# The table of tiles computed along the partitions and turned into rows by two small TensorE products

## The diff under test

Before, every partition computes the whole table: `tile_experts` compares the end of each expert with all 44 tile numbers (128x352) and sums, and `tile_plan` compares 21 due times with the 44 numbers (128x924) and sums twice. After, partition p computes the two numbers of tile p alone, in `plan_columns`, by comparing 8 and 21 values with a per-partition scalar (`id_f[:, 0:1]`, which is p + 1). Two TensorE products of these columns with the identity matrix write them as two rows of 44 into PSUM, between `up` and `h_tile` of tile 0, and `plan_rows` copies them as integers into partition 0 of `eid` and `plan`, where the registers are loaded from. `plan_columns` stands where `tile_experts` stood and `plan_rows` where `tile_plan` stood, so `eid` is now ready after the gate of tile 0 instead of before it. On ScalarE the wait for the plan moves behind the high part of h of tile 0.

```diff
--- before.py
+++ after.py
@@ -128,6 +128,7 @@
         sidx = sb("sidx", [P, NCOL], u32)
         eid = sb("eid", [P, NCOL], i32)
         tiles = sb("tiles", [P, 1], i32)
+        plan_col = sb("plan_col", [P, 2])
         tiles_whole = sb("tiles_whole", [P, 1], i32)
         plan = sb("plan", [P, NCOL + 1], i32)
         u0 = sb("u0", [P, 4])
@@ -164,7 +165,6 @@
         cmp8 = pt(NCOL * E)
         ntile, tend, tstart, last = (pt(E) for _ in range(4))
         when = pt(3 * (E - 1))
-        due = wflat[:, 2 * WALL:2 * WALL + NCOL * 3 * (E - 1)]
         plan_f, eid_f = pt(NCOL + 1), pt(NCOL)
 
 
@@ -187,6 +187,7 @@
         rank_ps = PS[:, 6 * 512:6 * 512 + NT * E]
         tot_ps = PS[:, 6 * 512 + 128:6 * 512 + 128 + NT * E]
         table_ps = PS[:, 6 * 512 + 256:6 * 512 + 256 + NCOL]
+        plan_ps = PS[0:1, 7 * 512 + D:7 * 512 + D + 2 * NCOL]
         logit_ps = PS[:, 7 * 512:7 * 512 + NT * E]
         warm_ps = PS[:, 7 * 512 + 256:7 * 512 + 256 + P]
 
@@ -217,6 +218,8 @@
         s_wl = sem("last_row_weights_ready")
         s_fill = sem("x_copied_to_result")
         s_ab = sem("attention_added")
+        s_col = sem("plan_columns_ready")
+        s_row = sem("plan_rows_ready")
         s_eid = sem("tile_experts_ready")
         s_ctl = sem("tile_plan_ready")
         s_zin = sem("gap_ready")
@@ -620,9 +623,9 @@
             act.wait_ge(s_uc[0], 2)
             act.wait_ge(s_uc[1], 1)
             silu(0)
-            act.wait_ge(s_ctl, 1)
             act.wait_ge(s_ht, 1)
             act.activation(hT[:, 0, :], hT_ps, ACT.Copy).then_inc(s_hhi, 1)
+            act.wait_ge(s_ctl, 1)
             split_due(0, 0)
 
             def y_copy(j):
@@ -851,44 +854,36 @@
                                    tile_f.rearrange("p (s a) -> p s a", a=1).to_broadcast([P, 2 * NT, NCOL]), ALU.is_equal))
             step(dve.tensor_tensor(oh, oh.bitcast(fp32), id_f.rearrange("p (s a) -> p s a", a=1)
                                    .to_broadcast([P, 2 * NT, NCOL]), ALU.mult))
-            cols = iota_c[:, 0:NCOL].rearrange("p (c a) -> p c a", a=1)
             n_at = len(AT) - 1
 
-            def tile_experts():
-
-                c8 = cmp8.rearrange("p (c e) -> p c e", e=E)
-
-                step(dve.tensor_tensor(c8, tend.rearrange("p (a e) -> p a e", a=1).to_broadcast([P, NCOL, E]),
-                                       cols.to_broadcast([P, NCOL, E]), ALU.is_le))
-                step(dve.tensor_reduce(eid_f, c8, AX.X, ALU.add))
-                step(dve.tensor_scalar(eid_f, eid_f, float(E - 1), None, ALU.min))
-                step(dve.tensor_copy(eid[:, :], eid_f))
-                step(dve.tensor_scalar(last, tend, -1.0, None, ALU.add))
-                step(dve.tensor_scalar(tiles[:, :], tend[:, E - 1:E], float(SURE), None, ALU.max))
-                step(dve.tensor_scalar(tiles_whole[:, :], tiles[:, :], -1, None, ALU.add))
-                dve.sem_inc(s_eid, 1)
-                dve.memset(plan_f, 0.0)
-
+            def plan_columns():
+
+                here = id_f[:, 0:1]
+                step(dve.tensor_scalar(cmp8[:, 0:E], tend, here, None, ALU.is_lt))
+                dve.tensor_scalar(last, tend, -1.0, None, ALU.add)
+                dve.tensor_scalar(tiles[:, :], tend[:, E - 1:E], float(SURE), None, ALU.max)
                 when3 = when.rearrange("p (a e) -> p a e", a=n_at)
                 for k, at in enumerate(AT[1:]):
                     dve.tensor_scalar(when3[:, k, 1:], tstart[:, 1:E - 1], float(at), None, ALU.add)
-                    ins = dve.tensor_scalar(when3[:, k, 0:1], tstart[:, 0:1], float(at), None, ALU.add)
-                step(ins)
+                    dve.tensor_scalar(when3[:, k, 0:1], tstart[:, 0:1], float(at), None, ALU.add)
+                step(dve.tensor_reduce(eid_f[:, 0:1], cmp8[:, 0:E], AX.X, ALU.add))
+                dve.tensor_scalar(plan_col[:, 0:1], eid_f[:, 0:1], float(E - 1), None, ALU.min)
+                dve.tensor_scalar(tiles_whole[:, :], tiles[:, :], -1, None, ALU.add)
                 step(dve.tensor_tensor(when3, when3, last[:, 0:E - 1].rearrange("p (a e) -> p a e", a=1)
                                        .to_broadcast([P, n_at, E - 1]), ALU.min))
-
-            def tile_plan():
-
-                was = due.rearrange("p (c w) -> p c w", c=NCOL)
-                step(dve.tensor_tensor(was, when.rearrange("p (a w) -> p a w", a=1)
-                                       .to_broadcast([P, NCOL, n_at * (E - 1)]),
-                                       cols.to_broadcast([P, NCOL, n_at * (E - 1)]), ALU.is_le))
-                step(dve.tensor_reduce(plan_f[:, 1:NCOL + 1], was, AX.X, ALU.add))
-
-                step(dve.tensor_reduce(eid_f, was[:, :, 0:E - 1], AX.X, ALU.add))
-                step(dve.tensor_tensor(plan_f[:, 1:NCOL + 1], eid_f, plan_f[:, 1:NCOL + 1], ALU.add))
-                dve.tensor_copy(plan[:, :], plan_f).then_inc(s_ctl, 1)
+                step(dve.tensor_scalar(when, when, here, None, ALU.is_lt))
+                dve.tensor_reduce(plan_f[:, 0:1], when, AX.X, ALU.add)
+                step(dve.tensor_reduce(plan_f[:, 1:2], when[:, 0:E - 1], AX.X, ALU.add))
+                dve.tensor_tensor(plan_col[:, 1:2], plan_f[:, 0:1], plan_f[:, 1:2], ALU.add).then_inc(s_col, 1)
+                dve.memset(plan[0:1, 0:1], 0)
+
+            def plan_rows():
+
+                dve.wait_ge(s_row, 1)
+                dve.tensor_copy(eid[0:1, :], plan_ps[:, 0:NCOL])
+                dve.tensor_copy(plan[0:1, 1:NCOL + 1], plan_ps[:, NCOL:2 * NCOL]).then_inc(s_ctl, 1)
                 dve.wait_ge(s_ctl, 1)
+                dve.sem_inc(s_eid, 1)
 
             for m in range(2 * NT // 4):
                 if m >= 2:
@@ -1077,7 +1072,7 @@
 
             softplus(0)
             softplus(1)
-            tile_experts()
+            plan_columns()
             add_cumsum(0)
             less_l2(0)
             less_l2(1)
@@ -1091,7 +1086,7 @@
                 step(dve.tensor_tensor(u0[:, :].rearrange("p (q b) -> p q b", b=B)[:, :, b], u0t[:, 5, :],
                                        u0t[:, 0, :], ALU.add))
             gate(0)
-            tile_plan()
+            plan_rows()
             h_lo(0)
             add_l3(0)
             softplus(3)
@@ -1333,6 +1328,10 @@
 
             pe.wait_ge(s_kb, 2 * NCH)
             up(0, 0, 0, lambda: pe.wait_ge(s_yr, 4 * NCH))
+            pe.wait_ge(s_col, 1)
+            for n in range(2):
+                ins = pe.matmul(plan_ps[:, n * NCOL:(n + 1) * NCOL], plan_col[:, n:n + 1], ident[:, 0:NCOL], start=True, stop=True)
+            ins.then_inc(s_row, 1)
             pe.wait_ge(s_E, 2)
             h_tile(0)
             pe.wait_ge(s_eid, 1)
```

## The program it belongs to

```python
def _L0_attn_ref(hidden_states, W_z, b_z, W_h, b_h, ln_w, ln_b, h0):
    k = hidden_states @ W_z.T + b_z
    log_z = -softplus(-k)
    log_coeffs = -softplus(k)
    log_tilde_h = _g_log(hidden_states @ W_h.T + b_h)   # log(relu(x)+0.5) or -softplus(-x)
    log_values = concatenate([_g_log(h0) broadcast, log_z + log_tilde_h], axis=1)
    a_star = pad(cumsum(log_coeffs, axis=-1), one row ahead)
    log_h = a_star + cumlogsumexp(log_values - a_star, axis=1)
    log_h = (log_h - log_h.mean()) / std(log_h, ddof=1)
    x = exp(log_h)[:, 1:, :] + hidden_states
    return layernorm(x) * ln_w + ln_b

def _L0_ffn_ref(hidden_states, w_gate, w1, w2, w3):     # 8 experts, top 2, hidden 256, inner 704
    x = hidden_states.reshape(-1, 256)
    routing_weights = softmax(x @ w_gate.T)
    routing_weights, selected_experts = top_k(routing_weights, 2)
    routing_weights = routing_weights / sum(routing_weights)
    out = zeros_like(x)
    for e in range(8):
        expert_weight = sum(routing_weights * (selected_experts == e), axis=-1)
        h = silu(x @ w1[e].T) * (x @ w3[e].T)
        out = out + h @ w2[e].T * expert_weight
    return out

x = hidden_states                                        # (2, 1024, 256), float32
xn = layernorm(x)
return x + _L0_attn_ref(xn, ...) + _L0_ffn_ref(xn, ...)
```

## The kernel as it stood

| | |
|---|---|
| time, median of 3 | 351.83 us (351.74 to 353.42) |
| the profiled execution | 352.66 us, span 350.8 us |
| mean granted clock of TensorE in it | 0.979 |
| PE busy | 323.4 us, 92% of the span |
| PEld busy | 272.7 us, 78% |
| DVE busy | 243.4 us, 69% |
| ACT busy | 229.2 us, 65% |
| POOL busy | 204.4 us, 58% |

### Its profile

The page is one execution under the profiler, slowest core; times in us unless marked ns, Lnnn a source line. Parts: engine busy times, 40 slices in busy tenths (PEclk is TensorE's granted clock), DMA queues, the critical chain, the costliest instruction groups (busy, mean ns, idle before and its releaser), DMA issues.

```text
span 350.8 us, 6683 instructions
## 1 busy us (share of the span) xinstructions
PE 323.4 (92%) x1964; PEld 272.7 (78%) x1964; DVE 243.4 (69%) x430; ACT 229.2 (65%) x365; POOL 204.4 (58%) x137
## 2 busy tenths in 40 slices
PE   8998999898999999899989899999999999999950
PEld 8773474587878889788878788789998997999940
DVE  5488778989996779959889942455498767553410
ACT  2548898564889993899974349963955565443420
POOL 4600004249977763897789927765398458863531
PEclk9999969999999999999999999999999999999995
DMA  7952922005434642345346432544265265456431
GB/s 258 347 215 94 308 87 60 17 0 160 101 98 92 167 97 48 76 101 141 58 87 164 98 56 41 142 105 101 33 157 139 61 77 92 50 90 84 56 49 15
DMA packets 19087, 37.01 MB, mean 105 GB/s; under 512 B 2272, under 2 KB 13536, under 8 KB 19008
## 3 DMA queue, kind: packets, MB, share of 16 engines
q0 software_dynamic: 9168, 11.97, 21.7%
q1 hardware_dynamic: 8496, 22.56, 20.7%
q10 hardware_dynamic: 1376, 1.85, 1.5%
HBM read 27.45 MB, written 11.03 MB: 110 GB/s over the span
## 4 chain that ended last, share of the span: by engine, by line
PE 28%; issue 17%; ACT 15%; DVE 15%; DMA 13%; POOL 6%; POOLq 2%; ACTq 2%; DVEq 0%
PE PS L1301 9%; DMA out<-work,sidx 7%; PE PS L1195 7%; DMA out<-xrow 5%; PE PS L1319 4%; ACT L718 3%; POOL work L390 2%; PE PS L1331 2%; POOL out L406 2%; DVE tmp L976 2%; ACT tmp L608 2%; ACT L710 2%; ACT wbuf L617 2%; DVE hT L971 2%; DVE A L1013 1%
## 5 line engine op out<-in xcount | busy, mean ns | idle before, releaser
L1301 PE MATMUL PS<-wbuf,xT 128*128 128x512 f32 (+1 forms) x648 | 148.0, 382 | 4.4 <-issue 3.5
L1301 PEld LDWEIGHTS PS<-wbuf,xT 128*128 128x128 f32 x648 | 117.2, 188 | 28.3 <-issue 8.7
L425 POOL TENSOR_TENSOR wbuf<-raw,wbuf x28 | 78.7, 2822 | 27.4 <-ACT wbuf L617 26.6
L406 POOL DMA_INDIRECT out<-work,sidx x35 | 62.2, 1778 | 46.9 <-ACT work L634 24.8
L1319 PE MATMUL PS<-wbuf,hT 128*128 128x256 f32 x648 | 86.8, 288 | 0.0
L1319 PEld LDWEIGHTS PS<-wbuf,hT 128*128 128x128 f32 x648 | 79.3, 189 | 1.9 <-issue 1.9
L390 POOL DMA_INDIRECT work<-xn_dram,gidx x39 | 51.2, 1312 | 50.2 <-DVE gidx L907 36.8
L971 DVE TENSOR_TENSOR hT<-PS,hT 128x768 fp32r<-128x768 f32 x36 | 34.2, 950 | 46.1 <-ACT hT L603 45.1
L608 ACT ACTIVATE tmp<-PS 128x512 f32<-128x512 f32 x72 | 31.6, 459 | 38.8 <-PE PS L1301 38.7
L976 DVE TENSOR_TENSOR tmp<-tmp,PS 128x512 f32<-128x512 f32 x72 | 34.9, 515 | 28.8 <-ACT tmp L608 27.9
L1331 PE MATMUL PS<-ident,tmp 128*128 128x128 f32 x216 | 30.2, 276 | 6.1 <-DVE tmp L976 6.0
(11 more groups left out here) (186 smaller groups left out, 367.3 us busy)
## 6 DMA issues: line engine op xcount, KB each, us to landing
raw<-w_main SPq DMA_DIRECT2D x24, 544.0 KB, 4.0
raw<-w_main SPq DMA_DIRECT2D x8, 416.0 KB, 3.5
xn_dram<-xrow SPq DMA_DIRECT2D x4, 516.0 KB, 5.9
out<-xrow POOLq DMA_DIRECT2D x4, 512.0 KB, 6.5
xrow<-x ACTq DMA_DIRECT2D x4, 256.0 KB, 5.8
xrow<-x SPq DMA_DIRECT2D x4, 256.0 KB, 5.2
small_sb<-small ACTq DMA_DIRECT2D x1, 768.0 KB, 8.3
work<-xn_dram,gidx POOLq DMA_INDIRECT x39, 4.1
```

What stands on the lines that cost most here:

```text
L406: pool.indirect_dma_start(out, bass.IndirectOffsetOnAxis(sidx[:, j:j + 1], 0), ysb[:, j % DEEP, :], None, compute_op=ALU.add).then_inc(s_s ...
L425: pool.tensor_tensor(lo, raw[:, ds(part, WP)], hi.bitcast(fp32), ALU.subtract).then_inc(s_w, 1)
L1301: ins = pe.matmul(PS[:, at:at + cols], xT[:, slot, xpart, q * P:(q + 1) * P], wbuf[:, w, wpart, q * 2 * F + at:q * 2 * F + at + cols], sta ...
```

## A guess before measuring

The prediction took TensorE to bound the time where the change acts. From 351.8 us it took 0.9 (tile 2's gate wait of 0.58 and 0.4 of issue) to reach 350.9 us, range 349.2 to 352.6.

## Measured

Run time stayed within half a per cent, down by 0.41%.

The changed kernel takes 350.58 us (median of 21 executions, 348.9 to 353.9) against 352.85 for the kernel before, run beside it (350.88 to 353.74). The ratio is 0.9959, with a 95% interval of 0.994 to 0.9977: about 1.4 us faster. The profiled execution of the changed kernel is not a typical one: it took 353.4 us, one of the five longest of the 21, with a span of 351.6 against 350.8 before, and its mean granted clock is 0.975 against 0.979.

A forecast was written before the change was run, and what follows sets the result against it.

The forecast's parts named there:

- The wait of ScalarE's first high part of h for the plan: ScalarE at tile 0: the copy waits for the plan; some 2.4 us come off ScalarE, almost nothing on TensorE's path.
- The new products are free: TensorE before the gate of tile 0: the two small products fall in a 0.60 us wait and add about nothing.
- the late tile experts: Before tile 1: they come as the transposes end, the register load already takes most of 1.07 us; at most 0.3 lost.
- The weight split comes forward, and tile 2 loses its wait for the gate: GpSimd's two pieces start some 2.5 us earlier; TensorE's 0.58 us wait at tile 2 goes, about 0.9 us gained.
- The wide plan off VectorE: VectorE at tile 0: the wide plan comes off it, with almost nothing of that on TensorE's own path.
- Only tile 2 was priced: The gain counted was tile 2's 0.58 us gate wait and 0.4 of issue behind it, about 0.9 us.
- The other side: Split pieces meet long VectorE operations of later tiles; two more gates late, 1.2 us each: about 354.2 us; slower, chance 0.09.

## Afterwards

### Why the prediction was right, and which of its steps failed

The forecast was 350.9 us, 0.9 below the 351.83 then known; measured were 350.58, and by the ratio 0.9959 the change is worth 1.4 us. Direction, size and range held; that the size did is in part luck, as shown below. A gate is VectorE's product that forms the gated h of a tile, a piece GpSimd's share of the split of a quarter of an expert's weights, and "from tile a to tile b" is the time between the starts of their first products in a profile. The steps:

- **The wait of ScalarE's first high part of h for the plan is not on TensorE's path: right.** With the old table, and only that wait moved behind the high part, the kernel took 352.41 us against 352.51 before.
- **The new products are free, the late tile experts cost at most 0.3 us: nearly right.** The products took 0.32 us in a wait that was there anyway. From tile 0 to tile 1 the kernels with the old table and whole pieces took 6.93 and 6.94 us, those with the new one 7.19 to 7.34, so 0.25 to 0.41 us are lost. The forecast allowed up to 0.3 for it and then left it out of the sum (0.58 and 0.4 us of waits, put at 0.9).
- **The weight split comes forward, and tile 2 loses its wait for the gate: the right mechanism, seen when the clock was up.** With the new table alone (ScalarE waiting in the old order; 350.45 us, so the whole gain) the first two pieces began at 71.58 instead of 74.72 us, the VectorE addition that ran beside them fell from 2.69 to 1.21 us, and the time from tile 2 to tile 3 fell from 8.23 to 6.97, by 1.3 us where 0.9 were forecast. In the profiled execution of the changed kernel itself the step failed: with the clock at half in tile 1, the third piece met the next long operation ahead of the gate (3.50 us), and the wait was 1.06 instead of 0.58.
- **The wide plan off VectorE is worth almost nothing: wrong.** The forecast took the wide plan (3.2 us on VectorE) for work off the path and put all of the gain on the earlier split. With 3.3 us of such work put back behind the new rows and the split as early, the kernel took 355.52 us, 0.97% above the kernel before: two long operations then ran beside the pieces at 3.03 and 3.52 us each, and TensorE waited 3.08 us for one gate. The lead of VectorE is what makes the early split a gain. Even with nothing to meet, GpSimd's pieces cut to 32 of 1,088 columns (the rest of the low parts left out), the way from tile 1 to tile 2 is 7.27 us with the old table and 6.87 with the new one.
- **Only tile 2 was priced: too small a term.** In the profile with the new table alone, the way from tile 1 to tile 4 fell by 2.2 us (22.89 to 20.72), and that from tile 4 to tile 15 by another 1.1 (86.14 to 85.07). That second part goes with the early split alone: every kernel whose split was late, the one with the old table and ScalarE's new order and the changed one with its split held back until late in the first product of tile 1 among them, took 86.14 to 86.24 there, and every kernel with an early split and whole pieces 85.07 to 85.14; with small pieces the old table takes 85.08 as well.
- **The other side, pieces moved into long VectorE operations, was the right danger.** It came about at tile 2 of the profiled execution, and in two experiments: holding the split back on the changed kernel gave 354.88 us (some of it ScalarE's own queue), putting the wide work back 355.52.

The main cause, then: VectorE's long operations and GpSimd's split pieces no longer meet ahead of the gates that TensorE waits for. From tile 0 to tile 15 the profile with the new table alone, at the full clock, takes 113.12 us and that of the kernel before 115.96, so 2.84 less. With the pieces cut to 32 columns in both kernels, 113.02 and 113.16 us are left, a distance of 0.14; the meeting cost the kernel before 2.8 us there.

Beside it stands a smaller gain that needs no meeting: VectorE's shorter queue. With small pieces, and with idle products on TensorE that hold its clock up ahead of tile 0, the profile of the kernel before reaches tile 15 1.2 us after that of the changed one, half of it by TensorE's waits for VectorE at tile 0 and half on the way from tile 1 to tile 2. The times of that pair, 346.57 and 346.18 us, are 0.4 apart, with more than 1 us of interval to either side. So how much of the 1.4 us is the shorter queue is not settled by the times; at the clock of the kernels compared, the profiles put it, less the cost of the late tile experts, at 0.14.

That 1.4 us are measured and not 2.8 has to do with the clock. With the old table, the split late and the clock at half in tile 1, the way from tile 0 to tile 15 was 115.27 us; the changed kernel with the same half clock took 116.29. There the change loses 1.0. Of the 21 executions of the changed kernel five took 353.3 to 353.9 us, at mean granted clocks of 0.973 to 0.978, the profiled one among them; the seven at 0.981 or 0.982 took 348.9 to 350.15. Where the clock fell in those that were not profiled is not on record, so the shares stay open. That the forecast's 0.9 came near 1.4 is therefore in part luck: the terms it left out, mainly tiles 3 to 15, and the clock, which it did not price, work against each other.

The Trainium skill, page "SBUF — State Buffer", section "Who interferes with whom", states: "A DVE instruction with two SBUF inputs contends with a GpSimd instruction that reads SBUF". The traces agree: the long additions and subtractions of 128x1024, which read both inputs from SBUF, take 1.22 us alone and up to 4.05 beside a piece (at 85.00 us in the kernel before), while the two products of a gate, which read one input from PSUM, took 0.95 us beside a piece (at 75.53 us in the kernel before) and 0.94 without one (at 100.38).

### What to carry to other kernels

Where VectorE and GpSimd both stream through SBUF, a shift of one of them by 2 us can be worth more, either way, than the work that was cut: look in the trace for long operations whose time varies (1.22 here, 3.5 there), and ask what the shift makes them meet next. Before pricing VectorE work as off the path, check whether it stands ahead of such operations. To tell contention from queue length, shrink the other engine's work in both kernels and compare the distance. Read it tile by tile, since a clock that falls in one of two profiles hides a difference of this size, and begin at a point ahead of the changed work: a start of tile 0 that itself waits for VectorE is no fixed point. More is left here than the change took: from tile 15 to tile 35 every kernel with whole pieces takes 148.7 to 148.9 us and every one with small pieces 143.7 to 144.1; how much of these 5 us is meeting was not tested.

### What the runs showed of the hardware

**The granted clock fell behind a stage of short products.** Ahead of tile 0 TensorE runs short products of 44 columns and waits for VectorE between them. In or behind that stage the granted clock fell to half in every profile without idle products, for a time that differed: the start of tile 0 lay between 61.97 and 63.80 us. With four idle products of 128x128 behind each of the eight groups, the clock was 1.00 from 46 to 54 us instead of 0.62, tile 0 began at 61.26 instead of 63.80, and the kernel before with small pieces went from 349.56 to 346.57 us (0.9906 and 0.9832 of the kernel before run beside each, so 2.6 us). That is more than the change studied here; on the kernel with whole pieces it was not tried.

**Which of two engines is held could not be read from the starts.** At tile 10 of the kernel before, and then of the one with the new table and ScalarE's old order, GpSimd's pieces and VectorE's subtraction start at the same distance, 0.15 us apart:

```profile
143.16 6.06 POOL L425 TENSOR_TENSOR wbuf<-raw,wbuf  x2 [0.42 <-issue]
143.31 3.56 DVE L994 TENSOR_TENSOR U<-U,xnT_M 128x1024 f32<-128x1024 f32 x1
...
147.52 0.88 PE L1331 MATMUL PS<-ident,tmp 128*128 128x128 f32 x6 [1.15 <-DVE tmp L976]
```

```profile
140.39 8.26 POOL L428 TENSOR_TENSOR wbuf<-raw,wbuf  x2 [0.42 <-issue]
140.54 1.22 DVE L989 TENSOR_TENSOR U<-U,xnT_M 128x1024 f32<-128x1024 f32 x1
```

In the first VectorE is held (3.56 us) and TensorE waits 1.15 for the gate; in the second GpSimd is held (8.26 for the two pieces instead of 6.06) and VectorE runs at 1.22. With whole pieces, every profile with a late split shows the first case and every one with an early split the second. From tile 10 to tile 11 that is 8.85 against 6.87 us, of which tiles 11 to 14 give back about 1.2. The same page of the Trainium skill states that issue order decides which engine is blocked; the recorded starts, equal to 0.01 us, do not show it here, and the cause stays open.
